# Reordering TensorE's work within the attention units of a four-layer block

**Trace summary.** The page is one execution under the profiler, slowest core; times in us unless marked ns, Lnnn a source line. Parts: engine busy times, 40 slices in busy tenths (PEclk is TensorE's granted clock), DMA queues, the critical chain, the costliest instruction groups (busy, mean ns, idle before and its releaser), DMA issues.

```text
span 682.5 us, 13253 instructions
## 1 busy us (share of the span) xinstructions
PE 614.7 (90%) x4523; PEld 492.6 (72%) x4567; DVE 528.4 (77%) x1305; ACT 401.6 (59%) x1339; POOL 250.1 (37%) x338
## 2 busy tenths in 40 slices
PE   4456999999999999989999999989999999999936
PEld 3245777777877878877788778768887788877725
DVE  7998688988786768858877788868664676868697
ACT  4255766767777646647667366567563666554531
POOL 2115664334333453323345433333332444430233
PEclk9997999999999999989999999999999999999977
DMA  8236452343672203331233222332342323110001
GB/s 269 79 148 215 149 167 71 104 163 119 210 259 101 101 15 105 109 104 74 105 122 103 90 101 101 101 102 101 102 162 100 102 101 101 16 33 1 1 0 62
DMA packets 36972, 72.86 MB, mean 107 GB/s; under 512 B 3342, under 2 KB 28586, under 8 KB 32810
## 3 DMA queue, kind: packets, MB, share of 16 engines
q1 hardware_dynamic: 36720, 72.00, 31.7%
q10 hardware_dynamic: 186, 0.02, 0.0%
HBM read 59.41 MB, written 12.60 MB: 106 GB/s over the span
## 4 chain that ended last, share of the span: by engine, by line
PE 73%; DVE 13%; issue 6%; ACT 5%; POOL 2%; DMA 0%; another core or an unknown queue 0%; DVEq 0%; POOLq 0%; ACTq 0%
PE bank L691 14%; PE bank L591 14%; PE bank L711 13%; PE bank L598 8%; PE bank L663 4%; PE bank L677 3%; PE bank L735 3%; PE bank L692 2%; PE bank L725 2%; PE bank L821 2%; PE bank L481 1%; PE bank L830 1%; DVE Cb L1749 1%; PE bank L750 1%; ACT KTt L1093 1%
## 5 line engine op out<-in xcount | busy, mean ns | idle before, releaser
L711 PEld LDWEIGHTS bank<-V,Pt 128*128 128x128 f32 x1024 | 127.7, 191 | 27.1 <-DVE Cb L1749 15.7
L1069 ACT ACTIVATE square<-bank 128x128 bf16<-128x128 f32 x372 | 98.4, 276 | 75.8 <-PE bank L591 46.7
L711 PE MATMUL bank<-V,Pt 128*128 128x129 f32 x1024 | 136.6, 276 | 2.2 <-DVE Cb L1749 1.2
L691 PE MATMUL bank<-QT,KTt 128*128 128x512 f32 x256 | 132.5, 599 | 2.9 <-POOL diag L1332 1.5
L1332 POOL TENSOR_TENSOR diag<-identb,nm 128x512 bf16<-128x512 bf16 x64 | 66.9, 1045 | 169.5 <-DVE nm L1734 169.4
L1052 ACT ACTIVATE Pt<-bank 128x512 f32<-128x512 f32 x128 | 76.8, 600 | 72.2 <-remote 46.3
L1734 DVE TENSOR_REDUCE nm<-bank 128x2 f32<-128x512 f32 x128 | 82.0, 682 | 36.2 <-PE bank L677 36.1
L1317 POOL TENSOR_TENSOR rs<-ve,mhalf 128x6 f32<-128x6 f32 x64 | 86.8, 1356 | 5.3
L591 PE MATMUL bank<-WQ,xq 128*128 128x256 f32 x512 | 80.4, 300 | 1.9 <-DVE xq L1645 1.3
L1749 DVE SCALAR_TENSOR_TENSOR Cb<-bank,ro,ism 128x128 bf16<-128x128 f32 x256 | 78.1, 347 | 4.5
L591 PEld LDWEIGHTS bank<-WQ,xq 128*128 128x128 f32 x512 | 68.1, 192 | 13.6 <-issue 7.6
(11 more groups left out here) (233 smaller groups left out, 1017.9 us busy)
## 6 DMA issues: line engine op xcount, KB each, us to landing
WQ<-wq_split SPq DMA_DIRECT2D x24, 1024.0 KB, 7.7
WH<-wh_split SPq DMA_DIRECT2D x24, 384.0 KB, 8.9
wq_split<-WQ SPq DMA_DIRECT2D x8, 1024.0 KB, 4.6
ism<-smooth_inverse SPq DMA_DIRECT2D x32, 256.0 KB, 6.4
wst<-in_L_xattn_wproj SPq DMA_DIRECT2D x16, 256.0 KB, 4.0
wh_split<-WH SPq DMA_DIRECT2D x8, 384.0 KB, 3.4
wst<-in_L_xattn_wq SPq DMA_DIRECT2D x8, 256.0 KB, 5.0
wst<-in_L_xattn_wqx SPq DMA_DIRECT2D x8, 256.0 KB, 5.1
```

Of the source, the lines that this page charges most:

```text
L691: nc.tensor.matmul(o[:], KTt[u % 2][:, x, t * P:(t + 1) * P], QT[u % 2][:, x, :], start=True, stop=False)
L711: last = nc.tensor.matmul(o[:, h * (P + 2):h * (P + 2) + P + 1], Pt[:, x, k, h * S + t * P:h * S + (t + 1) * P], V[u % 2][:, x, k, 0:P + 1 ...
L1069: last = A(square[:, t, h], head(t, h), ACT.Square, accum_out=ss[:, t, h:h + 1])
```

**Old kernel.**

- measured, median of 3: 684.87 us (682.72 to 685.02)
- profiled execution, its own time: 684.33 us
- its span: 682.5 us
- TensorE matmul busy: 614.7 us (90%)
- VectorE busy: 528.4 us (77%)
- ScalarE busy: 401.6 us (59%)
- GpSimd busy: 250.1 us (37%)
- mean granted clock of TensorE: 0.977

**Reference program.**

```python
x = x + wkv(w, u, layernorm(x), ctx)                      # a recurrence over 256 steps
x = x + int8_ffn(layernorm(x), kernel, bias)
# third layer, on h = layernorm(x)
ln_out = _ln(h, ln_w, ln_b)
q  = _ln(_fp8_linear(ln_out, wq,  ...).reshape(b, s, 8, 2, 128), qln_w, qln_b)
k  = _ln(_fp8_linear(ln_out, wk,  ...).reshape(b, s, 8, 128), kln_w, kln_b)
v  = _fp8_linear(ln_out, wv, ...).reshape(b, s, 8, 128)
qx = _ln(_fp8_linear(ln_out, wqx, ...).reshape(b, s, 8, 2, 128), qxln_w, qxln_b)
kx, vx = split(einsum('bsi,oi->bso', ctx, w_kv_x))        # kx through _ln as k
core, xout = gqa(q, k, v), gqa(qx, kx, vx)
x = x + einsum('bsi,oi->bso', div_clamp_fp8(concat([core, xout]), smooth), wproj) * scale
x = x + linear_attention(layernorm(x), conv_w, Wq, Wk, Wv, Wg, router_w, Wout)
```

**Patch.** Only the order of instructions changes. On TensorE, the context product of unit u+2's first half runs between the turn of unit u+1 and its first guard; the projection that follows leaves it out. From batch 1 on, z of the next batch is turned behind that projection. In the second unit of a batch, the second half of the output projection runs behind the first weighing, and the turn of the previous unit's outputs behind the turn of unit u+1. In unit 7 the three rounds of weights each move up by one place. ScalarE's list follows: the scaling of the last two quantised inputs goes behind the second round in batch 0, z is evacuated later from batch 1 on, and the outputs of the previous unit between the third and the fourth evacuation. VectorE's and GpSimd's lists stay as they are.

```diff
--- before.py
+++ after.py
@@ -608,7 +608,16 @@
                 else:
                     pe.wait_ge(s[f"ring{u % RING}_loaded"], loads_before(u))
 
-            def project(u, t):
+            def project_values(u):
+
+                b, g = divmod(u, G)
+                if u < G:
+                    pe.wait_ge(s["wc_evac"], u + 1)
+                if g == 0:
+                    pe.wait_ge(s["v_evac"], b + 1)
+                project_context(u, 0)
+
+            def project(u, t, context=True):
 
                 b, g = divmod(u, G)
                 if t == 0:
@@ -628,8 +637,10 @@
                 for p in range(2, 4):
                     if g == 0 and t == 0:
                         pe.wait_ge(s["xq4_ready"], 4 * b + p + 1)
-                    project_head(u, t, p)
-                project_context(u, t).then_inc(s["qkv_done"], 1)
+                    last = project_head(u, t, p)
+                if context:
+                    last = project_context(u, t)
+                last.then_inc(s["qkv_done"], 1)
 
             def project_first_context():
 
@@ -884,6 +895,8 @@
                     scores(u, 0, 1)
                 if u + 1 == G:
                     project(u + 1, 0)
+                    for r in round_of(u, 0):
+                        weights(*r)
                 project(u + 1, 1)
                 if 1 in steps:
                     turn_context(nb)
@@ -894,33 +907,38 @@
                 if u < SCORES_FIRST:
                     scores(u, 0, 1)
                 scores(u, 1, 0)
+                weigh(u, 0, 0)
                 if g == 1 and b:
                     project_out(b - 1, 1)
-                weigh(u, 0, 0)
-                if u >= 1 and not (g == 1 and b):
+                elif u >= 1:
                     turn_outputs(u - 1)
                 scores(u, 1, 1)
                 if 5 in steps:
                     ffn(nb)
                 weigh(u, 0, 1)
+                for r in round_of(u, 1 if u + 1 == G else 0):
+                    weights(*r)
+                turn(u + 1)
                 if g == 1 and b:
                     turn_outputs(u - 1)
-                for r in round_of(u, 0):
+                weigh(u, 1, 0)
+                for r in round_of(u, 2 if u + 1 == G else 1):
                     weights(*r)
-                turn(u + 1)
-                weigh(u, 1, 0)
-                for r in round_of(u, 1):
-                    weights(*r)
+                if u + 2 != G and u + 2 < UNITS:
+                    project_values(u + 2)
                 guard(u + 1, 0)
                 weigh(u, 1, 1)
-                if 6 in steps:
+                if 6 in steps and not b:
                     turn_z(nb)
                 if u + 2 != G and u + 2 < UNITS:
-                    project(u + 2, 0)
+                    project(u + 2, 0, False)
                 if 0 in steps:
                     turn_h(nb)
-                for r in round_of(u, 2):
-                    weights(*r)
+                if 6 in steps and b:
+                    turn_z(nb)
+                if u + 1 != G:
+                    for r in round_of(u, 2):
+                        weights(*r)
                 guard(u + 1, 1)
                 if g == 0 and u:
                     project_out(b - 1, 0)
@@ -1184,28 +1204,34 @@
                 if u >= 1 and not (u % G == 1 and u > G):
                     outputs(u - 1)
                 exps(u, 1, 1)
-                for r in round_of(u, 0):
+                for r in round_of(u, 1 if u + 1 == G else 0):
                     weights(*r)
+                if 1 in steps:
+                    differences(nb, 0, 1)
+                evacuate(u + 1, range(3))
                 if u % G == 1 and u > G:
                     outputs(u - 1)
-                if 1 in steps:
-                    differences(nb, 0, 1)
-                evacuate(u + 1)
-                if 7 in steps:
+                evacuate(u + 1, (3,))
+                if 7 in steps and u >= G:
                     over_scales(nb, (2, 3))
-                for r in round_of(u, 1):
+                for r in round_of(u, 2 if u + 1 == G else 1):
                     weights(*r)
+                if 7 in steps and u < G:
+                    over_scales(nb, (2, 3))
                 if 1 in steps:
                     differences(nb, 2, 3)
-                if 6 in steps:
+                if 6 in steps and u < G:
                     turned_z(nb)
                 if u + 2 != G and u + 2 < UNITS:
                     squares(u + 2, 0)
                     values(u + 2, 0)
                 if 0 in steps:
                     turned_h(nb)
-                for r in round_of(u, 2):
-                    weights(*r)
+                if 6 in steps and u >= G:
+                    turned_z(nb)
+                if u + 1 != G:
+                    for r in round_of(u, 2):
+                        weights(*r)
 
             u = UNITS - 1
             exps(u, 0, 0)
```

**Effect.** The kernel now needs 1.6% less time.

The changed kernel takes 673.22 us (median of 4 executions, 673.01 to 673.29) against 684.62 us for the kernel before beside it (4 executions, 682.72 to 685.02): a ratio of 0.9838, 95% interval 0.982 to 0.9857. The profiled execution took 673.29 us with a span of 671.5 us, 11.0 us less than before.

What follows compares the result with a forecast made beforehand. TensorE, busy 90% of the span, was taken as the bound. Waits of 5.6 + 1.6 + 1.5 + 1.0 = 9.7 us, 12.2 with the clock, less about 2.5 taken back, gave 675.5 us (671.5 to 680.5).

Steps and rivals of the forecast that it cites:

- The turn of z waits 3.0 us twice: Batches 2 and 3: 2.8 us of work ahead of the turn covers each 2.97 us wait for bank XB; 5.6 us go.
- The clock behind the wait: After the first z wait the granted clock averaged 0.66 over 10 us; if idle time caused it, about 2.5 us go.
- The turn of the outputs wins the 1.6 us: Its waits for the residual, 1.6 us in all, are covered by the turn of Q and K, over 1 us.
- The moved rounds of weights: Units 6 and 7: waits of 1.5 and 1.0 us for ScalarE's evacuation ahead of the output-weight rounds go.
- taken back by the later guard: Every guard starts 1.08 us later, delaying maxima, diagonals, scores and squares; new short waits take back about 2.5 us.
- the way to a slower kernel: Later guard not hidden by VectorE's queue: 0.5 us in 29 units, +14.5 us, about 690 us; slower by over 0.5%: 0.04.

**Why the prediction was right, and which of its terms were mis-sized.**

The prediction was 675.5 us (671.5 to 680.5), faster. The kernel went from 684.6 to 673.2 us. The main cause is the turn of z, a transpose on TensorE that prepares the next batch. It writes a PSUM bank that VectorE must have read first, and stood right behind the weighing that fills that bank. Moved behind the projection, it let TensorE do 1.7 us of other products instead of waiting, and 2.8 us where the context product stays in the projection. Added alone to the kernel before, it brings 8.5 of the 11.4 us (684.2 to 675.7 us).

**The turn of z waits 3.0 us twice, and the products in front of it cover that: right.** Its waits went from 5.9 us in all to 1.0 us. The prediction counted the whole 1.08 us of the context product that moved ahead of the weighing; it was worth 0.86 us, since with it there and the turn in its old place the wait was 2.11 us and not 2.97 us. The Trainium skill ("Trainium Architecture — The Big Picture", "Inside one NeuronCore") says that each engine has its own instruction stream and that they synchronize only through semaphores. The trace agrees: VectorE's read of the bank ends 2.0 us after the start of the row maxima ahead of it both before (300.00 to 302.00 us) and after (298.75 to 300.75 us), and with the turn of z alone moved it ends at 302.12 us, although TensorE did other work meanwhile. Only the position of the turn in TensorE's list decides how much of that shows.

**The clock behind the wait, about 2.5 us more: right, but it isn't the same in every execution.** Behind the 2.97 us of idle time ahead of z of batch 2 the granted clock was 0.50 for about 6 us (1.2 GHz, the lower level) in the kernel before, and the same products took 6.28 us up to the next scores instead of 3.47 us behind the equal wait for z of batch 3, where the clock stayed at 1.00. That is 2.8 us against the predicted 2.5 us. TensorE's rows of the kernel before at both places:

```profile
302.14 1.08 PE L481 MATMUL bank<-ident,tmp 128*128 128x128 f32 x4 [2.97 <-DVE Cb L1749]
...
308.42 2.09 PE L691 MATMUL bank<-QT,KTt 128*128 128x512 f32 x4
...
445.71 0.63 PE L481 MATMUL bank<-ident,tmp 128*128 128x128 f32 x4 [2.97 <-DVE Cb L1749]
...
449.18 2.09 PE L691 MATMUL bank<-QT,KTt 128*128 128x512 f32 x4
```

And its windows behind the first (PE, PEld, DVE, ACT, POOL busy, granted clock, DMA share, GB/s):

```profile
302.00:304.00 2.00, 1.86 (x9) 1.89 (x10) 0.00 (x0) 0.73 (x2) 0.40 (x1) 0.50 0.16 38
...
306.00:308.00 2.00, 2.00 (x8) 1.45 (x6) 0.00 (x0) 0.12 (x2) 0.00 (x0) 0.50 0.93 316
```

In traces of three kernels with the wait in place, the clock fell behind four of six such waits: one of two at 2.97 us (the kernel before), one of two at 2.11 us (the changed kernel with the turn put back), and both at 2.97 us in the changed kernel with the turn and the context product put back. In the five with the turn moved, where 0.4 to 0.5 us of wait is left, it fell behind none of ten. These counts tie the fall to the wait; why it didn't fall behind the other two stays open. The three kernels with the wait spread over 2.7 us (the kernel before, 682.6 to 685.25), 3.5 us (677.64 to 681.11) and 1.9 us (676.8 to 678.66), the five without it over 0.3 us (the changed kernel) to 1.5 us. That fits a fall in some executions and not in others, but each kernel has one trace only. The Trainium skill ("TensorE: Matmul & The Clock Gate", "Part 1") says that throttled is the default and that activity releases it, between 1.2 and 2.4 GHz; the two levels of the rows agree.

**The turn of the outputs wins the 1.6 us that it waits for the residual: mis-sized.** Putting the turn of the outputs and the output projection back in their old places costs 2.4 us, 0.8 us in each of three units. The prediction took the listed wait of 0.52 us as the price. With the wait, the next product starts 1.68 us after the start of the weighing ahead of it, and without it 0.89 us, as the rows of products that follow each other without a wait overlap. So the stop costs 0.79 us.

**The moved rounds of weights win their waits of 1.5 and 1.0 us: right in the sum, and half of it lost to another part.** Putting them back cost 1.4 us in the changed kernel. Where the context product stays behind the guard, they bring 2.7 us by the marks of the units (a mark is the start of GpSimd's second spreading of maxima in a unit, compared with the same mark of another kernel).

**About 2.5 us are taken back by the later guard: right in size, wrong in where.** With the context product alone put back behind the guard the kernel takes 670.8 us, 2.4 us less than the changed kernel. The prediction hung this on every guard and worked out no sum for it, so that its size fits is luck. By the marks 2.0 us of it falls in units 2 to 7, where weight rounds run and VectorE is busy 84% of the time (82 to 205 us) against 68% later (450 to 515 us). There, in unit 2, the first guard came 0.67 us later, VectorE sat idle 1.39 us for it instead of 0.52 us, and its next maxima came 0.67 us later, so that TensorE waited 0.58 us for a bank. Units 8 and 9 lose another 0.6 us, and from unit 9 on the 22 units lose together only some 0.4 us more. In unit 1 the context product ahead of the guard won 0.6 us, which the prediction left out. This also answers the way to a slower kernel, 0.5 us in each of 29 units: the whole cost is 2.4 us.

**The sum.** By the marks the turn of z brings 8.2 us and the rounds 2.7 us. The kernel with these two and the moved output projection, and without the context product ahead of the guard, is 13.3 us ahead of the kernel before at the last unit, which leaves 2.4 us for the output projection; putting that part back in the changed kernel gives the same 2.4 us in time. The context product takes back 2.7 us, which leaves the 10.6 us of the changed kernel. The prediction's sum was 9.7 us (9.7 of waits, 2.5 of the clock, 2.5 taken back); 0.8 of the 0.9 us between that and the marks is the output projection. Taken from 684.87 us this sum gives 675.2 us, and the prediction named 675.5 us. The profiled executions lie 11.0 us apart in span, 0.4 us of it behind the last mark, and the medians 11.4 us. The marks compare one execution of each kernel and differ by up to 0.7 us where nothing is moved yet, so the terms are good to about half a microsecond.

**Parts overlap.** The turn of z is worth 5.2 us with the context product ahead of the guard and 8.7 us without (4.9 and 8.2 us by the marks). That product by itself already covers 0.86 us of each wait (2.11 instead of 2.97 us), 1.7 us in all, but it pays for it in 29 units. The rest, some 1.8 us, was not separated; in the traces the clock fell behind one of the two waits with the context product ahead of the guard and behind both without. That the context product ahead of the guard is harmful only where the weight rounds run was not tried by moving it in the later units alone.

**What to carry to other kernels.**

Where the busiest engine waits for a PSUM bank, find the neighbour's read that frees it in the neighbour's own list, and put work on other banks in front of the waiting instruction. An instruction moved ahead of one on which another engine's loop hangs (here a guard whose maxima come back as a wait) costs time even where no wait is to be seen at that place, so try such filler behind that instruction instead. A wait can cost more than the idle time listed for it (here 0.79 us for 0.52 us), because the overlap of the products around it is lost too. A change that bundles several moves can hide a loser: with the one part left out the kernel was faster by 2.4 us.

**What the runs showed of the hardware that wasn't expected.**

The granted clock that a trace records isn't always the one that its products ran at. The windows of the changed kernel, and then of the kernel before, early in the kernel (PE, PEld, DVE, ACT, POOL busy, granted clock, DMA share, GB/s):

```profile
20.00:40.00 20.00, 7.87 (x30) 4.79 (x30) 18.84 (x53) 4.67 (x12) 1.66 (x3) 0.50 0.17 53
```

```profile
20.00:40.00 20.00, 7.80 (x30) 4.72 (x29) 18.84 (x53) 4.67 (x12) 1.74 (x3) 1.00 0.18 53
```

One is recorded at 0.50 and the other at 1.00, but the same four transposes took 1.11 us in both, again the changed kernel first:

```profile
23.06 1.11 PE L481 MATMUL bank<-ident,tmp 128*128 128x128 f32 x4 [0.81 <-DVE tmp L1656]
```

```profile
22.99 1.11 PE L481 MATMUL bank<-ident,tmp 128*128 128x128 f32 x4 [0.81 <-DVE tmp L1630]
```

Four such transposes took 1.08 us where 0.50 was recorded behind the first wait of the kernel before, and 0.63 us where 1.00 was recorded behind its second. So the products of both kernels ran here as they do at the lower level, and the recorded 1.00 doesn't fit them. The mean clocks of the two traces, 0.977 and 0.962, therefore don't say which kernel ran slower, and what the lower level costs where VectorE sets the pace isn't shown by these rows. Read the clock together with the duration of equal products; behind the turns of z the two agree.

The clock can fall behind 2.11 us of idle time in one trace and stay up behind 2.97 us in another.
